# Message sums of a graph network in batches of three tiles with nine slots

### Which function is being tuned?

```python
# l1: relational attention, 8 heads of 32
h_all = einsum('nf,rof->rno', x, W)                  # (8, 625, 8, 32)
h_src, h_dst = h_all[edge_type, src], h_all[edge_type, dst]
scores = leaky(einsum(h_src, attn_src) + einsum(h_dst, attn_dst))   # slope 0.2
w = exp(scores - max(segment_max(scores, dst), 0)[dst])
w = w / (segment_sum(w, dst) + 1e-12)[dst]
x = x + segment_sum(h_src * w[..., None], dst)
...
# l3: transformer convolution, 2 heads of 128
e = concat([cos((node_vec[src] - edge_weight)[:, None] * Wt + bt), edge_attr_128]) @ We
alpha = einsum(q[dst], k[src] + e) / sqrt(128)
alpha = exp(alpha - segment_max(alpha, dst)[dst])
alpha = alpha / (segment_sum(alpha, dst) + 1e-16)[dst]
x = x + segment_sum((v[src] + e) * alpha[..., None], dst) + x_norm @ Wskip + bskip
```

### What was edited?

Both sum loops go by batches of three tiles with nine slots, three batches. In l1 one instruction now makes three one-hots and one the messages of three tiles, ScalarE copies three tiles' weights at once, and the rows come back three tiles per transfer into eight buffers, which lie where the weights Wn were. VectorE's and the queue's parts of l1 are unrolled in full. TensorE's and ScalarE's loops, and VectorE's over the held tiles of l3, turn once in 18 tiles; TensorE loads its window register once in six tiles as before, and for each of the first 18 tiles. The slots lie in parts of the arena that are free by then.

```diff
--- before.py
+++ after.py
@@ -384,6 +384,25 @@
             for b in range(rest):
                 body(T // U, b)
 
+        LONG = 18
+
+        def long_tiles(eng, body, first, count, rest=0):
+
+
+            for b in range(LONG):
+                body(first, b)
+            with eng.Fori(first + 1, first + count // LONG) as i:
+                for b in range(LONG):
+                    body(i, b)
+            for b in range(rest):
+                body(first + count // LONG, b)
+
+        def long_tile(i, b, lag=0):
+
+            if isinstance(i, int) and not 0 <= i * LONG + b - lag < T:
+                return None
+            return i * LONG + (b - lag), (b - lag) % LONG
+
         def tile_at(i, b, lag=0):
 
             if isinstance(i, int) and not 0 <= i * U + b - lag < T:
@@ -817,9 +836,9 @@
             return dve.tensor_scalar(oh[:, slot, :], iota[:, 0:P], field(t, DLOC), None, ALU.is_equal)
 
 
-        def onehots_of(dve, t, b):
-
-            return dve.tensor_tensor(oh[:, b:b + 3, :], iota[:, 0:P].unsqueeze(1).broadcast_to((128, 3, P)),
+        def onehots_of(dve, to, t, b):
+
+            return dve.tensor_tensor(to[:, b:b + 3, :], iota[:, 0:P].unsqueeze(1).broadcast_to((128, 3, P)),
                                      srt[:, ds(t, 3), DLOC - 1].unsqueeze(2).broadcast_to((128, 3, P)), ALU.is_equal)
 
         def open_sums(pe, n):
@@ -839,6 +858,15 @@
                 k = 0 if isinstance(i, int) else b
                 if k == 0:
                     windows[0] = pe.value_load(widi[0:1, ds(tile[1], 1)], min_val=0, max_val=512 * 8 ** U)
+                w = pe.scalar_reg_alu(ALU.logical_shift_right, windows[0], 3 * k) if k else windows[0]
+                return pe.snap(pe.scalar_reg_alu(ALU.bitwise_and, w, 7 * 512), min_val=0, max_val=(W - 1) * 512)
+
+        def long_window(pe, i, b, lag):
+
+            if tile := long_tile(i, b, lag):
+                k = 0 if isinstance(i, int) else b % U
+                if k == 0:
+                    windows[0] = pe.value_load(widi[0:1, ds(tile[0], 1)], min_val=0, max_val=512 * 8 ** U)
                 w = pe.scalar_reg_alu(ALU.logical_shift_right, windows[0], 3 * k) if k else windows[0]
                 return pe.snap(pe.scalar_reg_alu(ALU.bitwise_and, w, 7 * 512), min_val=0, max_val=(W - 1) * 512)
 
@@ -1335,9 +1363,13 @@
         s16 = G1.work(P, W * 128)
         hbuf_at = G1.at
         hbuf = G1.work(P, 2 * W * (C + NH), u=2, w=W)
+        hx_at = G1.at
         hx = G1.work(128, U * (C + NH), u=U)
         sums_at = G1.at
-        msg1 = G1.work(128, 3 * (C + 8), u=3)
+        G1.work(128, 3 * (C + 8))
+        SLOTS = 9
+        msg1 = G1.work(128, SLOTS * (C + 8), at=hbuf_at + T * NH, u=SLOTS)
+        oh1 = G1.work(128, SLOTS * P, at=hbuf_at + T * NH + SLOTS * (C + 8), u=SLOTS)
         acc1 = G1.work(P, W * (C + 8))
         wt8 = G1.work(128, T * 8, t=T)
         rel8 = G1.work(128, T * NR, t=T)
@@ -1345,6 +1377,8 @@
         picked = G1.work(128, 2 * NR * NH, u=2)
         ss1 = G1.work(128, T * NH, at=hbuf_at, t=T)
         wt_at, wn_at = places[2]["WT"][0], places[2]["Wn"][0]
+        ROWS_B = 8
+        back = G1.work(128, ROWS_B * 3 * C, at=wn_at, b=ROWS_B)
         sc1 = G1.work(128, T * 9, at=wt_at, t=T)
         am1 = G1.work(128, T * 9, at=wt_at + T * 9, t=T)
         mv1 = max_views(G1, NH + 1, [G1.work(TH, 256 * (NH + 1), at=a, a=NH + 1, h=2) for a in (wn_at, sums_at, hbuf_at)])
@@ -1363,13 +1397,12 @@
             tiles(sp, store)
             for b in range(U):
                 sp.wait_ge(sem(f"stored{b}"), stored("l1s", T // U))
-            sp.wait_ge(sem("l1s_kept"), T)
-
-            def load(i, b):
-                i, t, s = tile_at(i, b)
-                wait_over(sp, "l1m_messages", t - U + 1)
-                sp.dma_start(hx[:, s, 0:C], he_tab[ds(t, 1), :, :].rearrange("a p c -> p (a c)")).then_inc(sem(f"rows_loaded{s}"), 16)
-            tiles(sp, load)
+            wait_empty(sp, "amax0")
+            for k in range(T // 3):
+                if k >= ROWS_B:
+                    sp.wait_ge(sem("l1m_messages"), 3 * (k - ROWS_B) + 3)
+                sp.dma_start(back[:, k % ROWS_B, :].rearrange("p (t c) -> p t c", t=3),
+                             he_tab[3 * k:3 * k + 3].rearrange("t p c -> p t c")).then_inc(sem(f"rows_loaded{k % ROWS_B}"), 16)
 
         def l1_pool(pool):
             pool.wait_ge(sem("indices_ready"), 1)
@@ -1415,13 +1448,13 @@
             pe.wait_ge(sem("weights1_ready"), 1)
 
             def body(i, b):
-                w = window_of(pe, i, b, 1)
-                if tile := tile_at(i, b, 1):
-                    _, t, s = tile
+                w = long_window(pe, i, b, 1)
+                if tile := long_tile(i, b, 1):
+                    t, s = tile
                     pe.wait_ge(sem("l1m_messages"), t + 1)
                     pe.wait_ge(sem("l1m_weights"), t + 1)
-                    add_up(pe, "l1m", w, oh[:, s % 3, :], msg1[:, s % 3, :], C + 8)
-            tiles(pe, body, 1)
+                    add_up(pe, "l1m", w, oh1[:, s % SLOTS, :], msg1[:, s % SLOTS, :], C + 8)
+            long_tiles(pe, body, 0, T, 1)
             close_sums(pe, "l1m", C + 8)
 
         def l1_scalar(act):
@@ -1459,11 +1492,14 @@
             act.wait_ge(sem("weights1_ready"), 1)
 
             def append(i, b):
-                _, t, s = tile_at(i, b)
-                wait_over(act, "l1m_product", t - 2)
-                act.activation(msg1[:, s % 3, C:C + 8], wt8[:, ds(t, 1), :].rearrange("p a h -> p (a h)"), ACT.Copy)\
-                    .then_inc(sem("l1m_weights"), 1)
-            tiles(act, append)
+                t, s = long_tile(i, b)
+                if s % 3 == 0:
+                    s %= SLOTS
+                    wait_over(act, "l1m_product", t - SLOTS + 3)
+                    act.activation(msg1[:, s:s + 3, C:C + 8], wt8[:, ds(t, 3), :], ACT.Copy).then_inc(sem("l1m_weights"), 3)
+            for b in range(U):
+                act.wait_ge(sem(f"stored{b}"), stored("l1s", T // U))
+            long_tiles(act, append, 0, T)
             take_sums(act, "l1m", acc1, C + 8)
 
         def l1_vector(dve):
@@ -1510,17 +1546,17 @@
             dve.tensor_tensor(typ[:, :, 0], typ[:, :, 0], typ[:, :, 1], ALU.add)
             dve.wait_ge(sem("weights1_ready"), 1)
 
-            def body(i, b):
-                if tile := tile_at(i, b):
-                    i0, t, s = tile
-                    wait_over(dve, "l1m_product", t - 2)
-                    onehot_of(dve, t, s % 3)
-                    dve.wait_ge(sem(f"rows_loaded{s}"), (i0 + 1) * 16)
-                    w8 = wt8[:, ds(t, 1), :].rearrange("p a h -> p (a h)")
-                    dve.tensor_tensor(msg1[:, s % 3, 0:C].rearrange("p (h d) -> p h d", h=NH),
-                                      hx[:, s, 0:C].rearrange("p (h d) -> p h d", h=NH),
-                                      w8.unsqueeze(2).broadcast_to((128, NH, HD)), ALU.mult).then_inc(sem("l1m_messages"), 1)
-            tiles(dve, body)
+            for b in range(U):
+                dve.wait_ge(sem(f"stored{b}"), stored("l1s", T // U))
+            for k in range(T // 3):
+                t, b = 3 * k, 3 * k % SLOTS
+                wait_over(dve, "l1m_product", t - SLOTS + 3)
+                onehots_of(dve, oh1, t, b)
+                dve.wait_ge(sem(f"rows_loaded{k % ROWS_B}"), 16 * (k // ROWS_B + 1))
+                dve.tensor_tensor(msg1[:, b:b + 3, 0:C].rearrange("p u (h d) -> p u h d", h=NH),
+                                  back[:, k % ROWS_B, :].rearrange("p (u h d) -> p u h d", u=3, h=NH),
+                                  wt8[:, t:t + 3, :].unsqueeze(3).broadcast_to((128, 3, NH, HD)), ALU.mult)\
+                    .then_inc(sem("l1m_messages"), 3)
             dve.wait_ge(sem("l1m_taken"), W)
             a = acc1.rearrange("p (w c) -> p w c", w=W)
             den = a[:, :, C:C + 8]
@@ -1817,7 +1853,8 @@
         sc3 = G3.work(128, T * 2, t=T)
         am3 = G3.work(128, T * 2, t=T)
         acc3 = G3.work(P, W * 258)
-        msg3 = G3.work(128, U * (C + 2), u=U)
+        oh3 = G3.work(128, SLOTS * P, u=SLOTS)
+        msg3 = G3.work(128, SLOTS * (C + 2), at=kvb_at, u=SLOTS)
         CUT = 15
         HELD = CUT * U
         LATE_B, LATE_N = 8, (T - HELD) // 3
@@ -1966,13 +2003,13 @@
             pe.wait_ge(sem("weights3_ready"), 1)
 
             def sums(i, b):
-                w = window_of(pe, i, b, 1)
-                if tile := tile_at(i, b, 1):
-                    _, t, s = tile
+                w = long_window(pe, i, b, 1)
+                if tile := long_tile(i, b, 1):
+                    t, s = tile
                     pe.wait_ge(sem("l3m_messages"), t + 1)
                     pe.wait_ge(sem("l3m_weights"), t + 1)
-                    add_up(pe, "l3m", w, oh[:, s, :], msg3[:, s, :], C + 2)
-            tiles(pe, sums, 1)
+                    add_up(pe, "l3m", w, oh3[:, s % SLOTS, :], msg3[:, s % SLOTS, :], C + 2)
+            long_tiles(pe, sums, 0, T, 1)
```

(23 more changed lines are left out.)

### What does the profiler show before the change?

The page is one execution under the profiler, slowest core; times in us unless marked ns, Lnnn a source line. Parts: engine busy times, 40 slices in busy tenths (PEclk is TensorE's granted clock), DMA queues, the critical chain, the costliest instruction groups (busy, mean ns, idle before and its releaser), DMA issues.

```text
span 2263.4 us, 36933 instructions
## 1 busy us (share of the span) xinstructions
PE 1803.1 (80%) x7082; PEld 1230.5 (54%) x7083; DVE 1222.7 (54%) x4123; ACT 560.8 (25%) x1944; POOL 620.3 (27%) x659
## 2 busy tenths in 40 slices
PE   3677777777799977773877778899999999977779
PEld 3333333333567855552434544677887777753357
DVE  8875555555222145547874477111452888775643
ACT  4002222222333333332232100312451111111021
POOL 0027777776000057760000000000001555530000
PEclk7559999999989865555998765998999999988989
DMA  4016666666210367771652000401462788981300
GB/s 173 0 44 171 171 168 170 168 170 157 119 75 0 106 185 209 199 199 44 179 155 101 0 0 0 172 1 61 144 206 74 239 243 266 296 254 77 105 7 12
DMA packets 174436, 289.82 MB, mean 128 GB/s; under 512 B 24788, under 2 KB 138087, under 8 KB 171561
## 3 DMA queue, kind: packets, MB, share of 16 engines
q1 hardware_dynamic: 135494, 166.19, 22.3%
q0 software_dynamic: 38880, 122.88, 20.0%
HBM read 229.14 MB, written 59.83 MB: 128 GB/s over the span
## 4 chain that ended last, share of the span: by engine, by line
PE 48%; issue 15%; DVE 12%; POOL 10%; DMA 10%; ACT 3%; DVEq 2%; POOLq 0%; ACTq 0%; SPq 0%
PE PSUM L773 14%; PE PSUM L751 11%; DMA arena_gnn<-xn_tab,arena_gnn 5%; POOL arena_gnn L894 5%; PE PSUM L847 4%; PE PSUM L1958 4%; POOL arena_gnn L905 4%; DMA arena_gnn<-h_tab,idx_hs 3%; PE PSUM L1960 3%; PE PSUM L1959 3%; PE PSUM L1710 2%; DVE arena_gnn L1520 2%; POOL arena_gnn L802 2%; PE PSUM L1953 1%; DMA he_tab<-arena_gnn 1%
## 5 line engine op out<-in xcount | busy, mean ns | idle before, releaser
L802 POOL DMA_INDIRECT arena_gnn<-kv_tab,idx_src x162 | 153.5, 948 | 846.4 <-DMA kv_tab<-arena_gnn 727.4
L847 PE MATMUL PSUM<-arena_gnn,oh 128*125 128x264 f32 (+1 forms) x648 | 194.5, 436 | 56.1 <-DVE arena_gnn L2056 29.1
L802 POOL DMA_INDIRECT arena_gnn<-h_tab,idx_hs x162 | 154.5, 953 | 297.0 <-DMA h_tab<-arena_gnn 242.5
L773 PE MATMUL PSUM<-arena_ffn 128*125 128x256 f32 (+1 forms) x1080 | 234.9, 376 | 1.1 <-ACT arena_ffn L760 1.1
L773 PEld LDWEIGHTS PSUM<-arena_ffn 128*125 128x125 f32 x1080 | 202.2, 194 | 31.6 <-ACT arena_ffn L760 2.1
L894 POOL DMA_INDIRECT arena_gnn<-in_blob_dram,idx_src x162 | 154.3, 952 | 197.4 <-DVE typ L613 146.9
L929 PE MATMUL PSUM<-arena_gnn 128*128 128x256 f32 x324 | 113.5, 432 | 110.2 <-ACT arena_gnn L964 109.8
L847 PEld LDWEIGHTS PSUM<-arena_gnn,oh 128*125 128x125 f32 x648 | 98.1, 190 | 152.5 <-issue 151.9
L817 DVE TENSOR_SCALAR oh<-iota,srt 128x125 f32<-128x125 f32 x486 | 149.3, 308 | 35.0 <-PE PSUM L847 20.4
L905 POOL DMA_INDIRECT arena_gnn<-xn_tab,arena_gnn x162 | 153.9, 950 | 49.4 <-issue 49.4
L847 PE MATMUL PSUM<-arena_gnn 128*125 128x512 f32 x324 | 165.8, 594 | 0.0
(11 more groups left out here) (349 smaller groups left out, 3361.9 us busy)
## 6 DMA issues: line engine op xcount, KB each, us to landing
he_tab<-arena_gnn SPq DMA_DIRECT2D x162, 128.0 KB
arena_gnn<-he_tab SPq DMA_DIRECT2D x162, 128.0 KB, 2.1
arena_ffn<-in_blob_dram SPq DMA_DIRECT2D x10, 2048.0 KB, 12.5
msg_tab<-arena_ffn SPq DMA_DIRECT2D x162, 64.0 KB
arena_gnn<-since_tab SPq DMA_DIRECT2D x27, 384.0 KB, 4.4
enc_tab<-arena_gnn SPq DMA_DIRECT2D x27, 384.0 KB, 2.8
arena_gnn<-msg_tab SPq DMA_DIRECT2D x81, 128.0 KB
arena_gnn<-enc_tab SPq DMA_DIRECT2D x81, 128.0 KB
```

The source lines that it names most:

```text
L773: ins = pe.matmul(bank(stage, v)[0:P, 0:n], a[:, k, P * v:P * v + P], w[:, k, :], start=k == 0, stop=k == K - 1 and bias is None)
L802: pool.indirect_dma_start(buf[:, b, :], None, table, bass.IndirectOffsetOnAxis(ap=idx[:, t:t + 1], axis=0)).then_inc(sem(f"gathered{b}"), 16)
L847: pe.matmul(PSUM[0:P, ds(w, n)], onehot, part, start=False, stop=False).then_inc(sem(loop + "_product"), 1)
```

### How long did it take before?

| | |
|---|---|
| time, median of 3 runs | 2261.49 us (2260.3 to 2271.74) |
| profiled execution | 2265.16 us, span 2263.4 us |
| TensorE busy | 1803.1 us, 80% of the span |
| VectorE busy | 1222.7 us, 54% |
| ScalarE busy | 560.8 us, 25% |
| GpSimd busy | 620.3 us, 27% |
| granted TensorE clock, mean | 0.855 |
| rows back from he_tab | 162 transfers of 128 KB, 2.1 us to landing |

### Faster or slower?

Change in run time: -1.0%.

The kernel after the change took 2243.89 us (median of four runs, 2242.28 to 2244.63) against 2263.48 before (median of four): a ratio of 0.990, 95% interval 0.988 to 0.992. So it is faster by 1%, 19.6 us, where 53 were predicted and 2232 us was the upper end of the range.

The account below looks back on a forecast made before the run. TensorE was to bound both sum loops: 18 x 0.51 + 0.98 + 0.66 = 10.8 us per 18 tiles, 97.4 a loop, saving 25.8 and 27.1, 53 us in all: 2208 us, 8 in 10 between 2186 and 2232.

Parts of the forecast that it names:

- VectorE's wait for the product leaves the path: Both message-sum loops: with nine slots VectorE can be three batches ahead, so TensorE becomes the limit.
- a turn together with its register load: TensorE's sum loops: weight load idle for 1.20 us instead of 0.22 once in six tiles; the difference put at 0.98.
- VectorE is fast enough: Both sum loops: VectorE needs 0.55 + 0.95 = 1.50 us for three tiles, 0.50 a tile, just within TensorE's 0.51.
- the larger transfers keep up: Attention layer's sum: transfers bring 128 KB in 0.60 us instead of 0.76; if not, half the gain is lost.
- The doubt that the three times longer loop would starve TensorE's sequencer: Both sum loops: a tile takes 0.80 us, 12 us more in all, 2273 us; chance of slower 0.03.
- A sum was put at 97.4 us: Each sum loop: 18 tiles take 10.8 us, 0.60 a tile, 97.4 us a loop.
- A register load without a turn: TensorE's sum loops: two more window-register loads without a branch in 18 tiles, estimated at 0.33 each, 0.66 together.
- The peeled first turn: First 17 tiles of each sum: no term of their own in the prediction, which took 0.60 us a tile throughout.
- The attention layer's sum was counted as 123.2 us: Attention layer before the change: 97.6 us of matmuls and 25.6 us of idle time, 0.76 a tile over 162 tiles.
- 25.8 and 27.1: Predicted savings in us: 25.8 in the attention layer's sum, 27.1 in the transformer layer's, 53 together.
- The floor of 0.51 us a tile: TensorE in both sum loops: unhindered weight loads of neighbouring tiles 0.51 us apart; throughout, 83 us a loop, about 2180.

### Why was the prediction wrong?

**The main cause.** TensorE loads the register with its window numbers once in six tiles, and once a tile in the first 17, and stands still for it. With those loads taken out, the arithmetic on the register kept and all sums sent to one bank, each sum fell from 110.6 us to about 89, and the kernel from 0.990 of the time before to 0.969; with the loads of the loop doubled it rose to 1.003. So the third batch of slots freed TensorE from VectorE, which made the kernel faster by 1%, and the loads took most of the rest of what was forecast: 41 of the 42 in each sum cost 21 to 22 us, where the forecast had 27 loads at 0.33 us, 8.9.

**What held.** The forecast said that with three batches of slots VectorE's wait for the product leaves the path. With six slots instead of nine and all else as changed, the sums took 9.4 and 11.8 us longer and the kernel 0.999 of the time before, so the third batch of slots brought the gain. It also held that a turn together with its register load costs 0.98 us (idle time of 1.16 to 1.22 us in front of a weight load instead of 0.22, so 0.94 to 1.00), that VectorE is fast enough, and that the larger transfers keep up: no instruction of VectorE in the attention layer's sum waited for one. The doubt that the three times longer loop would starve TensorE's sequencer of instructions did not come true: without register loads and arithmetic 38 matmuls ran over a turn without a gap.

**What failed.** A sum was put at 97.4 us and took 110.7 and 110.6.

- A register load without a turn was put at a third of the 0.98, 0.33 us. It measured 0.64 in front of a weight load (0.86 instead of 0.22), and 0.65 to 0.67 by doubling the loads. The turn by itself is then the smaller part, 0.30 to 0.36. Eighteen tiles took 11.66 us instead of 10.8, 6.7 us more over the eight turns of the loop; two loads at 0.64 instead of 0.33 are 0.62 of the 0.84, and most of the rest is that tiles without a load stood 0.51 to 0.56 us apart and not 0.51 throughout. The split was a guess, where only the sum of both had been read.
- The peeled first turn, 17 tiles, was put at the loop's 0.60 us each, 10.2 in all. It has a load for each tile, where the kernel before has one for each of its first five, and took 16.7 us, 6.5 more. With three loads there instead of 17 the sums were 6.5 and 7.4 us shorter, and these tiles took 10.2 us in the attention layer. So the loads made this miss. The lower clock was left out as well: in the first 3 us the granted clock was 0.50, which is 1.2 GHz, after TensorE had stood idle for 4.01 us. A tile took 0.97 us there with its load, and 0.90 without one in the run with three loads, against 0.51 without one at the upper level.
- The last tile adds 0.1 us: 6.7 + 6.5 + 0.1 = 13.3.
- The attention layer's sum was counted as 123.2 us before the change, busy time plus idle time, but 3.3 of the idle time lies ahead of the first product; from first to last it was 119.9. The transformer layer's was put at 124.5 and was 125.3. Saved were 9.2 us in the first and 14.7 in the second, not 25.8 and 27.1.
- The floor of 0.51 us a tile was taken for TensorE's own. It holds the shift, the mask and the address of each tile: with those out of the loop, tiles came every 0.445 us, and then VectorE was the limit, at 1.33 us for three tiles, not the 1.50 of its two durations added. This lost nothing against the forecast, but the true floor was lower than the one it named.

That a load costs more than 0.33 us could be read from the trace of the kernel before. Its instructions in the attention layer's sum, 1060 to 1186 us, with the shortest, median and longest in ns:

```profile
L841 PEldq TENSOR_LOAD <-widi x32: 296/299/312, 1063.6 to 1182.8; - x32
L841 PEldq FUSED_REGOPS  x32: 151/151/157, 1064.0 to 1183.2; - x32
L841 PEldq SEQ_ASSERT  x32: 18/18/18, 1064.2 to 1183.4; - x32
```

The three medians add up to 0.47 us for each load, 0.17 to 0.20 less than a load measured; nothing in the trace shows what fills the difference.

In the Trainium skill, "DMA: Bandwidth & Descriptors", section "Latency and other measured facts", gives a `tensor_load` a floor of about 600 ns. The load's own record lasted 295 to 315 ns in the kernel after, under that floor, so here the measurement decides; what each added load cost the sum, 0.65 to 0.67 us, lies near the figure. With 0.60 us for a load the sum would have come, by estimate, to 0.63 us a tile in the loop, where 0.65 was measured (11.66 us for 18). "Advanced Engine Details and Errata" of the Trainium skill, section "Sequencer Loop", says that other engine instructions can be read and queued while a control instruction executes. The turn without a gap in the run without loads fits that, if the turn's branch is such an instruction; behind a load of the register the next product takes its address from what was loaded, and there the gap stayed.

### What carries over to other kernels?

When an engine is freed from waiting for another, count what its own sequencer does between two instructions: a register load in TensorE's loop cost about 0.65 us here, more than the 0.51 us of a tile, and its instructions had rows of their own in the trace of the kernel before. Two costs that stand in one gap (a loop turn and a load) aren't to be split by guess, and the peeled first turn of a loop has to be read for what it repeats: here it raised the loads of a sum from 32 to 42. A releaser in the profile is who signalled last, which need not be what filled the gap: with only loads added, the gaps of 0.53 us between matmuls still named VectorE.

### What was not expected?

The shift, mask and address for a dynamic bank, a few register instructions of 0.03 to 0.04 us, cost TensorE 15 us or more in each sum of 162 tiles: with the loads out a sum took 88.7 us with this arithmetic, and 74.1 with it worked out ahead of the loop, where VectorE had become the limit. The 444 instructions of a sum add up to 16 us in the trace of the kernel after, so hardly any of their time seems to be hidden behind the products. The loop's turn cost nothing to be seen when no register work followed it, though VectorE's pace may have hidden it, and 0.22 us when some did. Two VectorE instructions of 0.55 and 0.95 us, one after the other, took 1.33 us a pair.
